# Taking the two query tiles of a batch one at a time on VectorE: addition, maximum, addition, maximum

### What is the reference?

```python
Q = proj(query, w_q, b_q, query.shape[1])
K = proj(key, w_k, b_k, key.shape[1])
V = proj(value, w_v, b_v, value.shape[1])
scores = jnp.einsum('bhqd,bhkd->bhqk', Q, K) / math.sqrt(D_K)
scores = scores + attn_bias[:, None, :, :]
pad = mask[:, None, None, :] == 0
scores = jnp.where(pad, jnp.float32(-1000000000.0), scores)
attn = jax.nn.softmax(scores, axis=-1)
out = jnp.einsum('bhqk,bhkd->bhqd', attn, V)
```

```python
h = jax.nn.relu(jnp.einsum('bsd,edh->ebsh', x, W1) + b1[:, None, None, :])
y = jnp.einsum('ebsh,eho->ebso', h, W2) + b2[:, None, None, :]
out = jnp.einsum('ebso,bse->bso', y, gates)
```

### Which lines change?

VectorE's order in a step was: addition of the first tile, addition of the second, maximum of the first, maximum of the second. Now the maximum of the first tile comes before the addition of the second. In the last batch, where VectorE subtracts the maxima itself, the first subtraction stays behind the scaling of the outputs.

```diff
@@ -2132,11 +2132,10 @@
             for n in range(FIRST, NB + 4):
                 if 0 <= 2 * (n + AHEAD) - 2 < NU:
                     add_bias(2 * (n + AHEAD) - 2)
+                    row_max(2 * (n + AHEAD) - 2)
                     add_bias(2 * (n + AHEAD) - 1)
                     if 2 * (n + AHEAD) - 2 >= OWN_SHIFT:
                         scale_outputs(n - 1)
-                    row_max(2 * (n + AHEAD) - 2)
-                    if 2 * (n + AHEAD) - 2 >= OWN_SHIFT:
                         own_shift(2 * (n + AHEAD) - 2)
                 if 0 <= 2 * (n + AHEAD) - 1 < NU:
                     row_max(2 * (n + AHEAD) - 1)
```

### What does the profiler show before the change?

The page is one execution under the profiler, slowest core; times in us unless marked ns, Lnnn a source line. Parts: engine busy times, 40 slices in busy tenths (PEclk is TensorE's granted clock), DMA queues, the critical chain, the costliest instruction groups (busy, mean ns, idle before and its releaser), DMA issues. The chain is left out here.

```text
span 1054.3 us, 22002 instructions
## 1 busy us (share of the span) xinstructions
PE 911.3 (86%) x7627; PEld 737.5 (70%) x7627; DVE 736.1 (70%) x1639; ACT 655.2 (62%) x1549; POOL 632.1 (60%) x706
## 2 busy tenths in 40 slices
PE   2788888899798998777799999999999988647995
PEld 1566666677698998555676676777777666547995
DVE  6789999283468678567899895555555568828774
ACT  2566667533465666677688886666666556445884
POOL 0457767637775174588877685444455466544764
PEclk9999999999898999899899999999999999869998
DMA  8980000001332242010000000000500000020311
GB/s 237 333 235 1 1 2 2 1 16 53 100 105 59 70 118 78 21 29 24 18 3 1 2 2 1 2 1 1 172 10 2 1 2 2 20 82 27 112 46 36
DMA packets 62288, 53.30 MB, mean 51 GB/s; under 512 B 7491, under 2 KB 54979, under 8 KB 61988
## 3 DMA queue, kind: packets, MB, share of 16 engines
q1 hardware_dynamic: 55588, 38.33, 12.6%
q0 software_dynamic: 6592, 13.58, 4.2%
HBM read 33.14 MB, written 21.99 MB: 52 GB/s over the span
## 5 line engine op out<-in xcount | busy, mean ns | idle before, releaser
L2180 POOL TENSOR_TENSOR ring<-ring,mx 128x1024 f32<-128x1024 f32 x94 | 178.3, 1904 | 104.2 <-DVE mx L2057 104.0
L1933 ACT ACTIVATE pT<-psT 128x512 f32<-128x512 f32 x192 | 114.6, 597 | 126.7 <-PE psT L1783 126.7
L1266 ACT ACTIVATE pT<-psS,b1copy 128x128 f32<-128x128 f32 x468 | 133.9, 370 | 70.3 <-PE psS L1209 70.2
L1783 PE MATMUL psT<-ident,ring 128*128 128x128 f32 x768 | 125.4, 287 | 30.0 <-POOL ring L2180 18.7
L1209 PE MATMUL psS<-ring 128*128 128x128 f32 x936 | 129.7, 284 | 14.5 <-DVE ring L1335 9.6
L1783 PEld LDWEIGHTS psT<-ident,ring 128*128 128x128 f32 x768 | 87.0, 145 | 76.3 <-issue 32.3
L1209 PEld LDWEIGHTS psS<-ring 128*128 128x128 f32 x936 | 118.3, 198 | 18.2 <-DVE ring L1335 11.9
L2049 DVE TENSOR_TENSOR ring<-psS,bias 128x1024 f32<-128x1024 f32 x96 | 112.7, 1215 | 12.5 <-PE psS L1772 10.8
L2057 DVE TENSOR_REDUCE mx<-ring 128x16 f32<-128x1024 f32 x96 | 112.2, 1209 | 0.0
L824 POOL TENSOR_TENSOR ring<-ring,rden 128x1024 f32<-128x1024 f32 x32 | 63.0, 1968 | 52.4 <-DVE rden L752 52.4
L1433 POOL DMA_INDIRECT xrows<-sorted_y,rows x64 | 62.0, 969 | 52.3 <-DMA sorted_y<-pT 34.4
(11 more groups left out here) (319 smaller groups left out, 2118.3 us busy)
## 6 DMA issues: line engine op xcount, KB each, us to landing
w<-w_dram SPq DMA_DIRECT2D x34, 256.0 KB, 6.0
sorted_x<-late SPq DMA_DIRECT2D x18, 256.0 KB, 3.4
ring<-sorted_x SPq DMA_DIRECT2D x18, 256.0 KB
sorted_y<-pT SPq DMA_DIRECT2D x17, 256.0 KB, 2.7
sorted_z<-blank_dram SPq DMA_DIRECT2D x2, 1584.0 KB, 10.3
x<-sorted_z SPq DMA_DIRECT2D x5, 264.0 KB, 4.2
xnT<-sorted_z SPq DMA_DIRECT2D x5, 264.0 KB, 4.6
ctxz<-ctxz_dram SPq DMA_DIRECT2D x1, 1056.0 KB, 5.6
```

Of the source, the lines that this page charges most:

```text
L1266: op = nc.scalar.activation(hs[:, j % 2, f, :], psS[:, j % 2, f * P:(f + 1) * P], func, bias=b1copy[:, j % 4, f:f + 1])
L1783: mm = nc.tensor.transpose(psT[:, i * P:(i + 1) * P], ring[:, u % NS, p * P:(p + 1) * P], ident[:])
L1933: nc.scalar.activation(pT[:, u % 2, 4 * h:4 * h + 4, :].rearrange("p a q -> p (a q)"), psT[:, :], ACT.Exp).then_inc(s_pT, 1)
L2180: nc.gpsimd.tensor_tensor(rows_, rows_, mx[:, u % 4, 0:NH].rearrange("p h -> p h ()").broadcast_to([P, NH, SK]), ALU.subtract).then_inc(s_ ...
```

### What were the times without the change?

| | before |
|---|---|
| median of 3 runs (lowest to highest) | 1057.1 us (1053.18 to 1058.99) |
| the profiled execution: time, span | 1056.08 us, 1054.3 us |
| TensorE matmul busy | 911.3 us (86%) |
| VectorE busy | 736.1 us (70%) |
| ScalarE busy | 655.2 us (62%) |
| GpSimd busy | 632.1 us (60%) |
| additions (L2049), 96 | 112.7 us, 1215 ns each |
| maxima (L2057), 96 | 112.2 us, 1209 ns each |
| subtractions on GpSimd (L2180), 94 | 178.3 us, 1904 ns each |
| granted TensorE clock, mean | 0.961 |

### What happened to the run time?

New time over old: 1.0085, so slower.

The changed kernel takes 1064.52 us (median of 5 runs, 1063.5 to 1066.65) against 1057.1 us (1053.18 to 1058.99) for the kernel before: a ratio of 1.0085, with a 95% interval of 1.0058 to 1.0111. It is slower, by 6 to 12 us.

The account below looks back on a forecast made before the run. TensorE was taken to set the pace in the 16 expert steps, stalling there for VectorE's second addition. Sum: 1057.1 + 8 (experts' stall) + 1 (lost overlaps) - 1.5 (GpSimd), about 1064.5 us, range 1057.5 to 1070 us.

Parts of the forecast that it names:

- The experts' stall: In the 16 expert steps, TensorE's first expert matmuls wait for the second addition: about 0.26 and 0.68 us, 8 us in all.
- Nothing gives it back: In the next step nothing recovers TensorE's stall, since the additions start when TensorE's own earlier matmuls allow it.
- The earlier maxima on GpSimd: At the stream's start, earlier maxima help GpSimd and shorten TensorE's 9 waits for its subtractions (18.7 us): 1.5 us saved.
- The lost overlap on VectorE: Where VectorE is nearly full, maxima no longer overlap the tail of the additions: about 1 us lost.
- The other side: All nine subtraction waits shrink 1.2 us each, ScalarE's later handovers hide the experts' stall: about 1047 us; faster by over 0.5%: 0.1.

### Why was the prediction right in its cause, and where its terms were off?

**The main cause.** The kernel became 0.85% slower because TensorE, which set the pace in the 16 expert steps, now stands before the score banks until VectorE has added the bias of the second tile. The maximum put in front of that addition delays it by 1.25 us (it ended 2.34 us after the first began, now 3.59 us); the slack was 1.0 and 0.6 us by turns. In all 16 steps the experts' matmuls now start 0.10 to 0.15 us after that addition's end. The 16 steps grew from 206.9 to 216.6 us. With the old order put back in those steps alone, the kernel took 1054.58 us, beside 1055.49 us for the kernel before in the same series (ratio 1.0005, 0.9979 to 1.003); with the new order in those steps alone, 1065.5 us (ratio 1.0107, 1.0071 to 1.0144).

**The experts' stall: forecast 8 us, measured 9.7 us.** The forecast was that the experts' matmuls would wait for the second addition. The cause and the alternation of small and large stalls were forecast, the size was too low: 0.26 and 0.68 us a step, rounded up to 1.0 us for two, against 0.42 and 0.84 us. The second addition ended where it was forecast to end (3.59 us after the first began, 3.60 us forecast). Mis-sized was what follows it: the experts' matmuls start 0.10 to 0.11 us after VectorE's end, and the eight of them then take 3.67 instead of 3.60 us. The forecast spoke of a handover, but gave it about 0.03 us a step.

**Nothing gives it back.** The forecast that later steps do not make up for the stall held: no step behind it is shorter than before. Each step's additions begin behind TensorE's own score matmuls, so a delay of TensorE delays the next additions as well.

**The earlier maxima on GpSimd: forecast to save 1.5 us, some 0.6 us seen at most.** The forecast was that GpSimd's subtractions, begun earlier, would shorten TensorE's waits for them. This step failed. TensorE waited 9 times, 19.2 us, for subtractions after the change and 9 times, 18.7 us, before it. In the kernel before, GpSimd came to eight of those nine subtractions straight from other work, idle for at most 0.02 us, so an earlier maximum could not start them earlier. From the first scores to step 22, ahead of the experts, the profiles of three kernels with the new order there show 202.7 to 203.2 us and those of three with the old one 203.1 to 203.9 us: 0.6 us between the means, with ranges that touch, so even that is not shown to come from the order.

**The lost overlap on VectorE: forecast 1 us, 1.3 us lost outside the experts, of which 0.5 us are this.** The forecast was that a maximum which needs the addition just before it no longer overlaps that addition's end, and that this costs time where VectorE is nearly full. A loss was met in three of the steps behind the experts: 13.02 became 13.28 us, 10.26 became 10.52, and 10.78 became 11.56. All three were found again, to 0.01 us, in the two further kernels that kept the new order in these steps (the one with the old order in the expert steps alone, and the one with transposes moved ahead of the experts), and none in the two that kept the old order there. In the first two steps, 0.5 us together, TensorE waits for an addition to the router's logits (L2089) that VectorE does behind the maxima. Here is that wait in the first of them, before and after:

```profile
843.52 0.63 PE L1738 MATMUL psO<-ident,xn 128*128 128x128 f32 x4 [1.91 <-DVE ctxz L2089]
```

```profile
849.21 0.63 PE L1738 MATMUL psO<-ident,xn 128*128 128x128 f32 x4 [2.17 <-DVE ctxz L2089]
```

In the third, 0.78 us longer, VectorE is late with router work, and the next score matmuls wait for its second addition. Before and after, the score matmuls of that step:

```profile
902.93 1.44 PE L1772 MATMUL psS<-xnT,qTs 32*128 32x256 f32 x16 [0.24 <-DVE ring L2049]
```

```profile
909.66 2.09 PE L1772 MATMUL psS<-xnT,qTs 32*128 32x256 f32 x16 [2.65 <-DVE ring L2049]
```

The second addition ends 0.14 us before these matmuls before (at 902.79) and 0.15 us before them after (at 909.51), so it is the last one waited for in both. The idle times, 0.24 and 2.65 us, differ by more than the step, because in the kernel before TensorE's work just ahead of these matmuls ran at a granted clock of 0.53 (900.0 to 902.7 us, after 2.23 us of idleness; nearly all of it at the lower of its two levels), and in the changed kernel at 1.00. So the second addition, delayed by a maximum, costs something outside the experts too, by the same mechanism, but in one step.

There the earlier maximum also paid, once. VectorE's router work has an operation (L1063) that ran beside GpSimd's second subtraction:

```profile
891.47 3.76 POOL L2180 TENSOR_TENSOR ring<-ring,mx 128x1024 f32<-128x1024 f32 x2 [2.41 <-DVE mx L2057]
894.07 1.24 DVE L1063 TENSOR_SCALAR ctxz<-ctxz 128x128 f32<-128x128 f32 x1
```

```profile
898.80 1.90 POOL L2179 TENSOR_TENSOR ring<-ring,mx 128x1024 f32<-128x1024 f32 x1 [0.48 <-DVE mx L2057]
900.27 0.51 DVE L1063 TENSOR_SCALAR ctxz<-ctxz 128x128 f32<-128x128 f32 x1
```

It ends 0.08 us after the subtraction in all six profiles, and takes 0.51 us in the three with the new order there and 1.24 to 1.25 us in the three with the old one. Counted from the score matmuls ahead of it, it ends 0.48 us earlier with the new order; that is what makes 0.78 us of the 1.25 us by which the second addition comes later. That the operation waits for GpSimd is inferred from these ends; no run took the subtraction away.

**The other side.** The prediction named a way to end faster: ScalarE's later handovers would hide the stall. This did not happen in the changed kernel. The stall was hidden when four transposes that wait for ScalarE were put ahead of the experts: the new order then took 1058.75 us and the old one 1060.83 us, with steps within 0.1 us of each other. What hid it was a new wait that costs the old order too.

**The sum.** By the traces of the two kernels the terms come to 9.7 (expert steps) + 1.3 (steps behind them) - 0.4 (steps ahead of them) = 10.6 us; the forecast sum was 7.5 us. The two medians differ by 7.4 us and the ratio's interval spans 6 to 12 us. That the median met the forecast time so closely is partly chance: the expert term was 1.7 us too low and the GpSimd term about 1 us too hopeful, both in the same direction, while the time ahead of the stream alone scatters over 6 us (421.5 to 427.5) in the six profiles.

### What carries over to other kernels?

Before one consumer is fed earlier, list all that wait for the steps that are put off: here an addition both fed the maximum and freed the PSUM banks that the pace-setting engine was about to overwrite. Read the slack from the trace, as the time from the last reader's end to the next writer's start; here a delay of 1.25 us over a slack of 1.00 and 0.58 us cost the difference and 0.17 us more for the handover, in every pass of the loop. A wait that never shows in the profile of before can still be the next one to bind.

### What did the runs show of the hardware?

A VectorE instruction that needs the result of the one just before it starts later than one that does not. After the change a maximum starts 1.25 us after its addition (721.69 to 722.94), while the next addition, which does not need that maximum, starts 1.13 us after it (722.94 to 724.07), before the maximum's 1.22 us are over. It is not the pair of operations: in the kernel before, a maximum that followed the addition of the other tile started 1.13 us after it. So a dependence between neighbours costs 0.12 us here, twice in a step now and not at all before. The Trainium skill, page "VectorE: DVE Perf Modes", section "The DRAIN you can't avoid", reports eight chained copies that took the same time with a semaphore after each as with one only after the last; for an addition and a maximum that waits for it these rows show a cost, and the measurement decides here.

The second addition now runs beside GpSimd's subtraction, and neither is slowed. Timeline after:

```profile
710.24 1.21 DVE L2049 TENSOR_TENSOR ring<-psS,bias 128x1024 f32<-128x1024 f32 x1
710.40 1.90 POOL L2179 TENSOR_TENSOR ring<-ring,mx 128x1024 f32<-128x1024 f32 x1 [7.30 <-DVE mx L2057]
```

The first addition of this step, at 707.84 us with GpSimd idle (its 7.30 us of idle time reach back beyond that), took 1.23 us, so 1.21 us is no more than it takes alone; and 1.90 us is the subtraction's mean before the change. The Trainium skill, page "SBUF — State Buffer", section "Who interferes with whom", says that a VectorE instruction with at most one SBUF input, outside its two-port modes, does not contend with GpSimd; the addition has one input in SBUF and one in PSUM, and this trace agrees.
